# New order of the first loads and casts, the last stores on another queue, and background products dealt out to attention pairs by VectorE's load

## The chip, the cores and the metric

One Trainium2 chip, all eight cores, one program that runs on each with its own data. A core has five engines with queues of their own: TensorE (PE, matrix products; PEld is its weight load), VectorE (DVE), ScalarE (ACT), GpSimd (POOL) and SyncE (SP, which here only issues DMAs). Each engine runs its instructions in the order in which the program lists them and waits on semaphores, so an instruction that waits holds up all that stand behind it. The time is that of the slowest core, in device microseconds (us). The profile is one execution on its slowest core, core 2.

## The reference

A transformer block on x of 2 x 8192 x 2048, float32, with attention and a gated MLP side by side on the same normalized input:

```python
xn = layernorm(x)
x = x + attn(xn, Wq, bq, Wk, bk, Wv, bv, Wo, bo) + ffn(xn, wq_gate, s_gate, wq_up, s_up, wq_down, s_down)

# attn: 16 heads of 128, 4 heads of K and V; rope on q and k; causal
scores = einsum('bhtd,bhTd->bhtT', q, k) / sqrt(128)
attn = (softmax(scores + causal_bias) @ v) @ Wo + bo
# ffn: weights are integers 0..255, W = (wq - 128) * scale[:, None]; hidden size 5632
gate, up = silu(xn @ Wg.T), xn @ Wu.T
ffn = (gate * up) @ Wd.T
```

## The kernel before

Four cores share a batch entry; each computes every fourth token, 2048 rows, as four quarters of 512. Every core computes K and V of all 8192 tokens itself. All products are bfloat16 tiles of 128 x 128 weights against up to 512 columns.

**Stages.** (1) Start: the 512 rows of the core's first quarter come as four tiles `x` (0 to 3), are normalized (VectorE `stat`, GpSimd `newt` for the reciprocal root, ScalarE `norm`), turned by TensorE (`T`) and copied by ScalarE (`te`) to `xnT`. Then `NPRE` gate and up products (`G`, `U`; 16 matmuls each) run while the first 512 tokens for K and V (tiles 4 to 7) are prepared the same way, and the K and V weights are loaded in 16 pieces (`wkvl`) and cast by ScalarE (`wkvc`). (2) 16 chunks of K and V, with the gate and up products of quarter 0 between them, all but the last `NPOST`. (3) Those last ones and the Q products of quarter 0. (4) Per quarter 16 heads ("units") of attention. (5) The last output projection (`O`, 16 products).

**Attention.** A unit of quarter q has 8q + 8 pairs of key blocks. For pair n TensorE multiplies (`S`, 2 matmuls), ScalarE takes the exponential (`exp`, into one of four buffers `pb`), and VectorE adds it to the running sum of the softmax (`acc`). Two pairs later TensorE does `AV`. The first 8q pairs are full, 512 columns; the last 8 cross the diagonal: VectorE masks them (`mask`), and they narrow from 512 to 64 columns. Then VectorE folds the sum (`uend`), and three small TensorE steps (`L`, `RT`, `RB`) with VectorE work between them (`rec`, `rTe`, `feat`) scale the unit's result. Pair n's `exp` waits for `acc` of pair n - 4, since it writes the same buffer.

**Background products.** Between the `S` and `AV` steps TensorE runs the rest of the quarter's work, gate, up, down, Q of the next quarter and O of the one before, in pieces of four matmuls. Their weights come as integers in raw buffers and are cast half by VectorE (`cA`), half by ScalarE (`cB`) into three buffers `wbf`; results are finished by ScalarE (`tanh`, `qev`) and VectorE (`a`, `gu`, `qrope`, `rev`).

**What sets the order.** `make_plan` steps through TensorE's program with a clock `p.t` of its own guesses (0.222 us a matmul) and puts every other engine's instructions into lists with a due time; each list is sorted by that time, and the engines then run it in order. How much background lies between the attention steps is decided by TensorE's time alone:

```python
att_done += dur
fill(b0 + (total - b0 - reserve) * att_done / att_total)
```

so a full pair gets eight times the background of one with 64 columns. The order of the start comes from constants in the same function:

```python
sk = 7.5 + 3.9 * tau if tau < 4 else max(nk - 13.0, before + 8.0)
p.on(p.sp, 13.0 + 1.8 * i, "wkvl", i)
p.on(p.act, 33.0 + 2.0 * i, "wkvc", i)
```

The output of a D or O product is loaded to `res` (SP), added to (`rev`, VectorE) and stored (`rst`, GpSimd's queue); the load of `res` m + 4 waits for store m.

## Time and profile before

| what | value |
|---|---|
| median of 3 runs | 4183.37 us (4074.5 to 4601.53) |
| the profiled execution | 4074.11 us, span of its slowest core 4072.6 us |
| spans of the eight cores | 4045.4 to 4072.6 us |
| TensorE busy | 3829.7 us, 94% of the span |
| VectorE, ScalarE busy | 2848.3 us (70%), 2304.9 us (57%) |
| mean granted TensorE clock, core 2 | 0.987 of full speed |

A busy TensorE is one with a matmul in its pipeline; the last matmul before a wait counts as busy for its whole latency, so that the stretch in which nothing new starts is longer than the idle time shows.

### The profile page before, as it was taken

The numbers are of one execution on the slowest core, as the hardware profiler recorded it, in microseconds if no ns is written. First come the engines' busy times: TensorE is split into PE (matmuls) and PEld (weight loads), VectorE is DVE, ScalarE is ACT, GpSimd is POOL, SyncE is SP. The second block draws the span as 40 slices with busy tenths as digits, with TensorE's granted clock in tenths as the row PEclk, the third lists the DMA queues.
The fourth block names the chain that finished last, engine by engine and source line by source line (L and its number), as shares of the span: only waits on it lengthen the run. The fifth ranks groups of instructions, "written<-read, shape, count | busy, mean of one in ns | idle before, by whom it ended". The sixth has DMA issues, their size and how long they took to land.

```text
span 4072.6 us, 73222 instructions; the slowest of 8 cores (4045.4 to 4072.6 us)
## 1 busy us (share of the span) xinstructions
PE 3829.7 (94%) x20108; PEld 1794.0 (44%) x20108; DVE 2848.3 (70%) x4381; ACT 2304.9 (57%) x2269; POOL 433.1 (11%) x812
## 2 busy tenths in 40 slices
PE   4999999999888999999999999999999999999997
PEld 2444444444434444444444444444444444444443
DVE  3666666646776666666767777777768888888871
ACT  5555555534443555555545666666546677776760
POOL 2344445400000100000000000000000000000001
PEclk9999999999999999999999999999999999999999
DMA  7444544365444863335445533344455533333546
GB/s 242 151 140 148 173 162 165 132 214 183 131 121 149 285 196 98 100 92 160 148 151 178 154 103 109 103 129 142 138 146 170 176 109 111 113 108 105 148 129 170
DMA packets 210693, 598.74 MB, mean 147 GB/s; under 512 B 24960, under 2 KB 24960, under 8 KB 197120
## 3 DMA queue, kind: packets, MB, share of 16 engines
q1 hardware_dynamic: 188352, 520.64, 42.4%
q0 software_dynamic: 21952, 73.42, 5.0%
q8 instruction: 182, 2.98, 0.3%
q14 instruction: 207, 1.70, 0.1%
HBM read 520.56 MB, written 73.40 MB: 146 GB/s over the span
## 4 chain that ended last, share of the span: by engine, by line
PE 72%; DVE 9%; issue 8%; ACT 4%; DMA 4%; POOL 2%; DVEq 1%; SPq 0%; ACTq 0%; POOLq 0%
PE P L1370 24%; PE P L1401 13%; PE P L1462 9%; PE P L1481 9%; PE P L1417 4%; PE P L1385 4%; PE P L1331 4%; PE P L1340 4%; ACT pb L1293 1%; DVE acc L1144 1%; PE P L1313 1%; DVE st L957 1%; DVE pb L1125 1%; POOL yb L878 1%; DMA kt_scr<-kout 1%
## 5 line engine op out<-in xcount | busy, mean ns | idle before, releaser
L1370 PE MATMUL P<-xnT,wbf 128*128 128x512 bf16 x5632 | 1397.9, 381 | 44.4 <-DVE feat L1187 22.1
L1293 ACT ACTIVATE pb<-P,ccol 128x1024 bf16<-128x1024 f32 x832 | 918.0, 1110 | 568.0 <-PE P L1462 526.3
L1144 DVE TENSOR_TENSOR acc<-acc,pb 128x1024 f32<-128x1024 f32 x720 | 881.2, 1224 | 315.3 <-ACT pb L1293 266.3
L1370 PEld LDWEIGHTS P<-xnT,wbf 128*128 128x128 bf16 x5632 | 535.1, 98 | 668.6 <-issue 86.2
L1401 PE MATMUL P<-guT,wbf 128*128 128x512 bf16 x2816 | 706.2, 384 | 10.2 <-DVE guT L1039 3.7
L1481 PE MATMUL P<-pb,kvb 128*128 128x512 bf16 (+14 forms) x2560 | 660.7, 340 | 49.1 <-DVE pb L1125 45.7
L1462 PE MATMUL P<-qT,kvb 128*128 128x512 bf16 (+7 forms) x2560 | 671.2, 344 | 8.6 <-ACT pb L1296 4.6
L1256 ACT ACTIVATE wbf<-raw,n 128x2048 bf16<-128x2048 uint8 (+1 forms) x304 | 538.8, 1774 | 239.6 <-PE P L1370 110.0
L1296 ACT ACTIVATE pb<-P,ccol 128x896 bf16<-128x896 f32 (+6 forms) x448 | 299.9, 683 | 295.7 <-PE P L1462 230.1
L1401 PEld LDWEIGHTS P<-guT,wbf 128*128 128x128 bf16 x2816 | 265.6, 98 | 304.9 <-issue 24.2
L1147 DVE TENSOR_TENSOR acc<-acc,pb 128x896 f32<-128x896 f32 (+6 forms) x448 | 310.1, 692 | 110.0 <-DVE pb L1125 107.0
L1481 PEld LDWEIGHTS P<-pb,kvb 128*128 128x128 bf16 x2560 | 242.1, 98 | 322.6 <-issue 75.2
L1462 PEld LDWEIGHTS P<-qT,kvb 128*128 128x128 bf16 x2560 | 246.4, 98 | 287.6 <-issue 31.4
L1020 DVE TENSOR_SCALAR wbf<-raw 128x2048 bf16<-128x2048 uint8 (+1 forms) x304 | 327.9, 1080 | 31.5 <-PE P L1401 12.0
L924 POOL DMA_DIRECT2D z_scr<-res x64 | 34.5, 540 | 2474.1 <-DVE res L1195 1947.7
L1417 PE MATMUL P<-feat,wbf 128*128 128x512 bf16 x1024 | 252.4, 382 | 16.1 <-DMA wbf<-wo_scr 9.9
L1385 PE MATMUL P<-xnT,wbf 128*128 128x512 bf16 x1024 | 247.0, 381 | 9.9 <-DVE feat L1187 4.0
L1340 PE MATMUL P<-wkv_s,xc 128*128 128x512 bf16 x1024 | 231.5, 379 | 0.0
L1331 PE MATMUL P<-xc,wkv_s 128*128 128x512 bf16 x1024 | 224.9, 381 | 3.2 <-ACT xc L1230 3.2
L1027 DVE SCALAR_TENSOR_TENSOR aa<-tt,P 128x512 f32<-128x512 f32 x176 | 120.3, 684 | 101.2 <-ACT tt L1263 100.4
L1263 ACT ACTIVATE tt<-P,hsg 128x512 f32<-128x512 f32 x176 | 120.4, 684 | 123.7 <-PE P L1370 121.8
L1039 DVE SCALAR_TENSOR_TENSOR guT<-P,gsc,aa 128x512 bf16<-128x512 f32 x176 | 131.6, 748 | 64.4 <-PE P L1370 62.0
(103 smaller groups left out, 2809.1 us busy)
## 6 DMA issues: line engine op xcount, KB each, us to landing
raw<-wgu SPq DMA_DIRECT2D x176, 512.0 KB, 4.3
kvb<-kt_scr SPq DMA_DIRECT2D x320, 256.0 KB, 3.3
kvb<-v_scr SPq DMA_DIRECT2D x320, 256.0 KB, 3.9
xb<-x_perm SPq DMA_DIRECT2D x64, 1024.0 KB, 5.7
raw<-wd SPq DMA_DIRECT2D x128, 352.0 KB, 3.9
wbf<-wq_scr SPq DMA_DIRECT2D x48, 512.0 KB, 4.6
wbf<-wo_scr SPq DMA_DIRECT2D x48, 512.0 KB, 5.7
raw<-wq_t SPq DMA_DIRECT2D x16, 1024.0 KB, 8.5
```

Of the source, the lines that this page charges most:

```text
L1020: e.tensor_scalar(out=wbf[n % 3][:, 0:w], in0=src[:, 0:w], scalar1=-128.0, scalar2=None, op0=ALU.add).then_inc(s_cA, 1)
L1144: e.tensor_tensor(out=acc[:], in0=acc[:], in1=pb[n % 4][:], op=ALU.add).then_inc(s_acc, 1)
L1256: e.activation(out=wbf[n % 3][:, a:w], in_=src[:, a:w], func=AF.Identity, bias=n128[:]).then_inc(s_cB, 1)
L1293: e.activation(out=pb[n % 4][:], in_=SB[n % 2], func=AF.Exp, scale=EXPS, bias=ccol[q % 2][:, h:h + 1]).then_inc(s_e, 1)
L1331: kmm = e.matmul(out=BK[use % 2], lhsT=wkv3[:, dt, g * 128:(g + 1) * 128], rhs=xc3[:, dt, :], start=(dt == 0), stop=(dt == 15))
L1340: vmm = e.matmul(out=BK[2 + j % 2], lhsT=xc3[:, dt, t4 * 128:(t4 + 1) * 128], rhs=wkv3[:, dt, 512:1024], start=(dt == 0), stop=(dt == 15))
L1370: gmm = e.matmul(out=BK[b], lhsT=wbf[it % 3][:, wo_ + dt * 128:wo_ + (dt + 1) * 128], rhs=xnT3[:, dt, :], start=(dt == 0), stop=(dt == 15))
L1385: qmm = e.matmul(out=BK[b], lhsT=wbf[it % 3][:, dt * 128:(dt + 1) * 128], rhs=xnT3[:, dt, :], start=(dt == 0), stop=(dt == 15))
L1401: dmm = e.matmul(out=BK[b], lhsT=wbf[it % 3][:, hh * 128:(hh + 1) * 128], rhs=gu3[:, ht, :], start=(ht == 0), stop=(ht == 43))
L1417: omm = e.matmul(out=BK[b], lhsT=wbf[it % 3][:, ft * 128:(ft + 1) * 128], rhs=feat[(16 * q + ft) % QF][:], start=(ft == 0), stop=(ft == 15))
L1462: smm = e.matmul(out=SB[n % 2][:, h * 512 + c0:(h + 1) * 512], lhsT=kvb[blk % 3][:, ko:ko + 128], rhs=qT[U % QR][:, c0:512], start=True, s ...
L1481: amm = e.matmul(out=BK[4 + U % 2][:, cc0:512], lhsT=kvb[blk % 3][:, ko:ko + 128], rhs=pb[n % 4][:, h * 512 + cc0:(h + 1) * 512], start=(i ...
```

## The change

**Start.** `NPRE` goes from 10 to 12. A written-out list `FIRST_LOADS` puts the first 31 loads of SP in one row ahead of all others: the four x tiles, then weights, K and V weight pieces and x tiles mixed, and the rope table last. The due times of `stat`, `norm` and the casts of tiles 0 to 7 come from tables. The 16 `wkvc` casts are dealt out in turn to VectorE (even) and ScalarE (odd), with a semaphore each. The first three `cB` casts of ScalarE get later due times. ScalarE runs a one-column exponential (`warm`) ahead of its program.

On ScalarE, at the start of its program, these rows stood before (`xnb` is a normalized tile, `xnT` the copies of the turned tile, `wbf<-raw` a cast of a gate-up weight, `wkv_s` one of the K and V weights):

```order
L1213 ACTIVATE xnb_107<-xb_104,nmr_101,rstd_98 128x2048
L1230 COPY xnT<-P 128x8x128 x2
L1213 ACTIVATE xnb_108<-xb_105,nmr_102,rstd_99 128x2048
L1256 ACTIVATE wbf_45<-raw_0_109,n_64 128x2048
L1230 COPY xnT<-P 128x8x128 x2
L1256 ACTIVATE wbf_46<-raw_1_110,n_64 128x2048
L1213 ACTIVATE xnb_107<-xb_106,nmr_103,rstd_100 128x2048
L1256 ACTIVATE wbf_47<-raw_2_111,n_64 128x2048
L1230 COPY xnT<-P 128x8x128 x2
L1213 ACTIVATE xnb_108<-xs_123,nmr_101,rstd_98 128x2048
L1230 COPY xnT<-P 128x8x128 x2
```

and now:

```order
L1256 ACTIVATE warm<-n_64 128x1
L1264 ACTIVATE xnb_108<-xb_105,nmr_102,rstd_99 128x2048
L1281 COPY xnT<-P 128x8x128 x2
L1264 ACTIVATE xnb_109<-xb_106,nmr_103,rstd_100 128x2048
L1281 COPY xnT<-P 128x8x128 x2
L1264 ACTIVATE xnb_108<-xb_107,nmr_104,rstd_101 128x2048
L1284 CAST wkv_s<-wkvf_126 128x1024
L1281 COPY xnT<-P 128x8x128 x2
L1264 ACTIVATE xnb_109<-xs_124,nmr_102,rstd_99 128x2048
L1284 CAST wkv_s<-wkvf_128 128x1024
L1281 COPY xnT<-P 128x8x128 x2
L1307 ACTIVATE wbf_45<-raw_0_110,n_64 128x2048
```

The three gate-up casts have gone behind the fourth tile; two casts of K and V weights stand between the tiles in their place.

Further down ScalarE's row, where tiles 4 to 7 for K and V are normalized and copied to `xc`, it stood before (`wbf_45` is here the seventh gate-up weight, `tt` the activation of a gate product):

```order
L1230 COPY xc<-P 128x8x128 x2
L1233 CAST wkv_s<-wkvf_124 128x1024
L1233 CAST wkv_s<-wkvf_125 128x1024
L1213 ACTIVATE xnb_107<-xb_106,nmr_101,rstd_98 128x2048
L1256 ACTIVATE wbf_45<-raw_0_109,n_64 128x2048
L1233 CAST wkv_s<-wkvf_126 128x1024
L1230 COPY xc<-P 128x8x128 x2
```

and now, from the normalizing of tile 6 on:

```order
L1264 ACTIVATE xnb_108<-xb_107,nmr_102,rstd_99 128x2048
L1307 ACTIVATE wbf_45<-raw_0_110,n_64 128x2048
L1284 CAST wkv_s<-wkvf_126 128x1024
L1314 ACTIVATE tt<-P,hsg 128x512
L1281 COPY xc<-P 128x8x128 x2
L1264 ACTIVATE xnb_109<-xb_105,nmr_103,rstd_100 128x2048
L1307 ACTIVATE wbf_46<-raw_1_111,n_64 128x2048
L1284 CAST wkv_s<-wkvf_128 128x1024
L1281 COPY xc<-P 128x8x128 x2
```

The cast of the seventh weight now stands ahead of the copies of tile 4 (the first `xc` row of this piece), and that of the eighth ahead of those of tile 5.

**Background.** Each pair gets a share by what it asks of VectorE (`helper`), less what TensorE's own work on the pair covers. The background of a quarter stays the same, and so does its order; in quarter 0 a unit holds 43.7 background matmuls on the mean before and after, in quarter 3 136. Counted over the 14 inner units of each quarter, the matmuls between the full pairs go from 94.3 to 40.0 (quarter 1), 117.1 to 58.9 (quarter 2) and 114.0 to 60.9 (quarter 3); those among the eight diagonal pairs from 57.4 to 111.7, 34.6 to 92.9 and 22.3 to 75.4.

On TensorE, at the end of a unit in quarter 3 (`qT` against `kvb` is an S step, `pb` against `kvb` an AV step, the others are background), it stood before:

```order
L1462 MATMUL P<-qT_148,kvb_178 128x64 x2
L1481 MATMUL P<-pb_172,kvb_178 128x192
L1481 MATMUL P<-pb_172,kvb_178 128x160
L1462 MATMUL P<-qT_131,kvb_176 128x512 x2
L1370 MATMUL P<-xnT,wbf_45 128x512 x4
L1481 MATMUL P<-pb_173,kvb_178 128x128
L1481 MATMUL P<-pb_173,kvb_178 128x96
L1462 MATMUL P<-qT_131,kvb_176 128x512 x2
```

and now:

```order
L1513 MATMUL P<-qT_148,kvb_177 128x64 x2
L1421 MATMUL P<-xnT,wbf_46 128x512 x16
L1532 MATMUL P<-pb_173,kvb_177 128x192
L1532 MATMUL P<-pb_173,kvb_177 128x160
L1421 MATMUL P<-xnT,wbf_46 128x512 x4
L1421 MATMUL P<-xnT,wbf_47 128x512 x16
L1513 MATMUL P<-qT_149,kvb_178 128x512 x2
L1532 MATMUL P<-pb_174,kvb_177 128x128
L1532 MATMUL P<-pb_174,kvb_177 128x96
```

Thirty-six background matmuls stand between the last S step of the unit and the first of the next one, where there were none.

**End.** The last 16 stores go from GpSimd's queue to SP's, with four semaphores of their own, and stand there between the loads of the O weights. Every load of `res` is put 2.5 us later in the plan.

```diff
-NPRE = 10
+NPRE = 12
+FIRST_STAT = [9.0, 12.7, 16.3, 20.0, 33.0, 41.5, 53.5, 62.0]
+FIRST_NORM = [16.0, 20.0, 24.5, 28.5, 41.0, 49.5, 61.0, 69.5]
+FIRST_CAST = [28.2, 25.5, 28.9, 30.9, 34.5, 36.5, 43.0, 44.7,
+              48.3, 49.8, 55.0, 56.6, 63.3, 65.0, 68.5, 70.2]
+FIRST_LOADS = [("x", 0), ("x", 1), ("x", 2), ("x", 3), ("w", 0), ("wkvl", 0), ("wkvl", 1),
+               ("wkvl", 2), ("wkvl", 3), ("w", 1), ("x", 4), ("wkvl", 4), ("wkvl", 5), ("w", 2),
+               ("x", 5), ("wkvl", 6), ("wkvl", 7), ("w", 3), ("wkvl", 8), ("wkvl", 9), ("x", 6),
+               ("wkvl", 10), ("wkvl", 11), ("w", 4), ("x", 7), ("wkvl", 12), ("wkvl", 13),
+               ("w", 5), ("wkvl", 14), ("wkvl", 15), ("tab", 0)]
...
     for i in range(16):
-        p.on(p.sp, 13.0 + 1.8 * i, "wkvl", i)
-        p.on(p.act, 33.0 + 2.0 * i, "wkvc", i)
+        p.on(p.act if i % 2 else p.dve, FIRST_CAST[i], "wkvc", i)
+    for k, load in enumerate(FIRST_LOADS):
+        p.on(p.sp, -10.0 + 0.01 * k, *load)
...
-                p.on(p.pool, p.t + 1.0, "rst", m)
+                p.on(p.sp if kind == "O" and q == 3 else p.pool, p.t + 1.0, "rst", m)
                 if m + 4 < len(RES):
-                    p.on(p.sp, p.t + 4.0, "res", m + 4)
+                    p.on(p.sp, p.t + 6.5, "res", m + 4)
...
+        def helper(n):
+
+            U, i = PAIRS[n]
+            t = 0.15 + 2.1 * (512 - pair_c0(n)) / 1000.0
+            if i >= 8 * q:
+                t += 0.46
+            if i == unit_pairs(U) - 1:
+                t += 4.6
+            return t
+
+        use = (sum(helper(n) for n in pairs) + 0.35 * total) / (att_total + total)
+
+        def share(n):
+
+            return max(0.05, helper(n) - use * 4 * (512 - pair_c0(n)) / 512 * MM)
...
-            att_done += dur
-            fill(b0 + (total - b0 - reserve) * att_done / att_total)
+            share_done += share(n) / 2
+            fill(b0 + (total - b0 - reserve) * share_done / share_total)
...
-        cast[n] = max(used[n - 3] + 0.15, cast[n - 1] + 0.01) if n >= 3 else 21.5 + 2.0 * n
+        cast[n] = max(used[n - 3] + 0.15, cast[n - 1] + 0.01) if n >= 3 else (
+            28.3, 32.0, 40.6)[n]
         if not plain(n):
             p.on(p.dve, cast[n], "cA", n)
-            p.on(p.act, cast[n], "cB", n)
+            p.on(p.act, cast[n] + ((5.3, 7.0, 0.1)[n] if n < 3 else 0.0), "cB", n)
...
+                elif kind == "rst":
+                    rk, q, dt = RES[n]
+                    e.wait_ge(s_rev, n + 1)
+                    e.dma_start(out=outT[dt * 128:(dt + 1) * 128, q * 512:(q + 1) * 512],
+                                in_=res[n % 4][:]).then_inc(s_fst[n % 4], 16)
...
+                elif kind == "wkvc":
+                    e.wait_ge(s_wkl[n % 4], 16 * (n // 4 + 1))
+                    e.tensor_copy(out=wkv3[:, n, :], in_=wkvf[n % 4][:]).then_inc(s_wkc[0], 1)
...
+            e.activation(out=warm[:], in_=n128[:], func=AF.Exp)
```

## Rows read from the trace of the kernel before

**Rows 1.** The page: the span, and its part 1, busy time.

```profile
span 4072.6 us, 73222 instructions; the slowest of 8 cores (4045.4 to 4072.6 us)
...
PE 3829.7 (94%) x20108; PEld 1794.0 (44%) x20108; DVE 2848.3 (70%) x4381; ACT 2304.9 (57%) x2269; POOL 433.1 (11%) x812
```

**Rows 2.** Busy time by stretch; the first row names the columns.

```profile
core 2: us, PE busy (x) PEld busy (x) DVE busy (x) ACT busy (x) POOL busy (x), PEclk, DMA share, GB/s
0.00:113.00 113.00, 54.87 (x290) 27.80 (x291) 46.07 (x98) 65.69 (x54) 23.85 (x68) 0.90 0.76 235
...
980.00:1283.00 303.00, 253.80 (x1475) 123.06 (x1474) 225.34 (x480) 140.24 (x176) 5.94 (x11) 0.93 0.42 122
1283.00:2110.00 827.00, 802.45 (x4135) 372.49 (x4134) 554.85 (x856) 437.99 (x437) 27.64 (x51) 1.00 0.50 156
2110.00:3022.00 912.00, 878.73 (x4441) 404.64 (x4440) 672.93 (x920) 546.61 (x536) 17.42 (x32) 1.00 0.45 134
3022.00:3955.00 933.00, 897.74 (x4451) 410.16 (x4450) 762.06 (x947) 656.45 (x626) 15.81 (x29) 1.00 0.45 131
3955.00:4073.00 118.00, 94.78 (x431) 41.38 (x429) 22.60 (x33) 7.34 (x5) 10.79 (x20) 0.93 0.61 163
```

**Rows 3.** Waits of TensorE over the whole span: total, times, longest.

```profile
PE P L1481 <- DVE pb L1125: 45.7, 61, 2.4
...
PE P L1370 <- DVE feat L1187: 22.1, 27, 2.0
...
PE P L1417 <- DMA wbf<-wo_scr: 9.9, 4, 4.0
```

**Rows 4.** Timeline of ScalarE at the start: start, duration, what, [idle before it].

```profile
16.99 1.28 ACT L1213 ACT_TABLE_LOAD   x1 [16.99 <-POOL rstd L891]
18.29 2.09 ACT L1213 ACTIVATE xnb<-xb,nmr,rstd 128x2048 bf16<-128x2048 f32 x1
...
23.55 2.10 ACT L1213 ACTIVATE xnb<-xb,nmr,rstd 128x2048 bf16<-128x2048 f32 x1
25.55 2.00 ACT L1256 ACTIVATE wbf<-raw,n 128x2048 bf16<-128x2048 uint8 x1
...
36.81 2.13 ACT L1213 ACTIVATE xnb<-xs,nmr,rstd 128x2048 bf16<-128x2048 f32 x1
```

**Rows 5.** Timeline of TensorE: the first gate and up products, the first K products.

```profile
42.36 16.24 PE L1370 MATMUL P<-xnT,wbf 128*128 128x512 bf16 x64 [1.31 <-ACT xnT L1230]
...
112.58 15.28 PE L1331 MATMUL P<-xc,wkv_s 128*128 128x512 bf16 x64 [3.21 <-ACT xc L1230]
```

**Rows 6.** Timeline of TensorE in quarter 3: background, then an S step.

```profile
3317.83 1.03 PE L1370 MATMUL P<-xnT,wbf 128*128 128x512 bf16 x4
3318.69 0.59 PE L1462 MATMUL P<-qT,kvb 128*128 128x512 bf16 x2
```

**Rows 7.** Waits of VectorE in 980 to 1283, quarter 0.

```profile
DVE acc L1147 <- DVE pb L1125: 25.9, 106, 0.6
DVE pb L1125 <- ACT pb L1296: 16.3, 20, 2.1
```

**Rows 8.** VectorE in 3022 to 3955, by shape: count | busy, mean ns | idle before.

```profile
L1144 DVE TENSOR_TENSOR acc<-acc,pb 128x1024 f32<-128x1024 f32 x368 | 450.4, 1224 | 106.6 <-ACT pb L1293 76.4 <-DVE acc L1144 19.7 <-issue 3.4
L1020 DVE TENSOR_SCALAR wbf<-raw 128x2048 bf16<-128x2048 uint8 x43 | 52.3, 1218 | 0.0
L1039 DVE SCALAR_TENSOR_TENSOR guT<-P,gsc,aa 128x512 bf16<-128x512 f32 x44 | 32.9, 747 | 5.6 <-PE P L1370 5.6
L1027 DVE SCALAR_TENSOR_TENSOR aa<-tt,P 128x512 f32<-128x512 f32 x44 | 30.0, 681 | 0.6 <-ACT tt L1263 0.6
```

**Rows 9.** The chain that ended last, in 3980 to 4073.

```profile
3996.03 7.80 DMA outT<-res
```

**Rows 10.** Timeline of the last products and the last addition.

```profile
4013.65 18.90 PE L1417 MATMUL P<-feat,wbf 128*128 128x512 bf16 x80 [3.11 <-DMA wbf<-wo_scr]
...
4060.01 0.75 DVE L1200 SCALAR_TENSOR_TENSOR res<-P,cst,res 128x512 f32<-128x512 f32 x1 [2.70 <-PE P L1417]
```

50 lines of the change are left out of this document (30 added, 20 removed).

## The prediction

> **What bounds the kernel now.** The page comes first [rows 1]: TensorE is busy for 94% of the span, VectorE for 70%, so only what TensorE waits for can be won, and it waits for 243 us (4072.6 less 3829.7). The view by stretch then says where [rows 2]. The start, up to 113, has 58 us of idle TensorE and a granted clock of 0.90 on the mean; quarter 0 has 49 us in 303, at a clock of 0.93; quarters 1 to 3 have 24.6, 33.3 and 35.3 us, 93 in all, at full clock; the last 118 us have 23. The waits of TensorE name the releasers [rows 3]: AV steps wait 61 times for VectorE's mask, background products 27 times for `feat`, and four of the last O products wait for their weights. TensorE is the bound, and VectorE's queue is what it mostly waits for, except at both ends, where it is loads.
>
> The profiled execution took 4074.1 us, which the lowest of the three runs repeats to within 0.4; their median is 109 higher. My sum starts from 4074.1 and forecasts an execution like it. Differences under about 2% are what a measurement of this kernel can hardly tell from none.
>
> **The start.** Three casts of 2.0 us [rows 4] stood between the tiles on ScalarE, and its function table was loaded when the first tile was already waiting (at 16.99, 1.28 us). The warming instruction takes that load out of the way. With nothing between them one tile follows the other after 5.26 us (18.29 to 23.55), the two small casts fitting into the wait for the turned tile. So the fourth tile's `norm` starts at 16.99 + 3 x 5.26 = 32.8 instead of 36.81, and the first product, 5.55 later as today, at 38.3 instead of 42.36 [rows 4, 5]. From there the least that TensorE needs is 16.2 for the first four products (with their slow beginning, as in the row), 27.6 for eight more at 3.45 (four matmuls take 0.86 from start to start [rows 6]) and some 3.6 for turning tiles 4 to 7: the first K product at 85.7 instead of 112.58, with two products of 3.45 more done. That would be a gain of 26.9 + 6.9 = 33.8, the upper bound.
>
> I do not believe all of it, because of where the seventh gate-up weight stands. On SP it is behind all 31 listed loads, 21 MB with the constants. At the rate of the start's busy DMA (235 GB/s at a share of 0.76, so 309 at full [rows 2]) this is 68 us if SP never stops. But it stops: each piece of K and V weights waits for a cast four pieces earlier, those casts now stand in two queues between activations of running products, and I count a halt of 2 us near 51 and of up to 8 between 60 and 72. The seventh weight lands at about 80. On ScalarE its cast stands ahead of the copies of tile 4, the eighth's ahead of those of tile 5. TensorE can therefore not turn tile 5 before about 85, and each of the next three tiles costs 5 to 6 us more: first K product at about 102. The gain is 112.6 - 102 + 6.9 = **17** (10, if three tiles take 8 us each, to 34). The cover of the longer product run is that of the loads; where they are late, tiles 4 to 7 are next.
>
> **Quarter 0.** Here VectorE is the longer engine. It is busy for 225 of 303 us [rows 2] and is held at least 25.9 more between its own mask and sum [rows 7]; TensorE's work is 16 units of 43.7 x 0.216 + 4.5 x 0.863 = 13.3, or 213 us. The change removes no VectorE instruction. What it can win is at most VectorE's other 52 us, of which 16.3 is waiting for exponentials of pairs that TensorE brought late [rows 7]; the rest is in many small waits. Removing background from between the first pairs brings these sooner, but the same background then stands between the last S step and the next unit. I take a fifth of the 52, **11** (0 to 30).
>
> **Quarters 1 to 3.** The diagonal pairs are where VectorE falls behind; the question is what full pairs lose. Quarter 3 by parts of a unit: full pairs, before, TensorE 24 x 0.863 + 114 x 0.216 = 45.3; VectorE 23 sums of 1.224 = 28.2 and 114/32 gate-up pairs of 1.218 + 0.681 + 0.747 = 2.65 [rows 8], 9.4, together 37.6. Diagonal pairs: TensorE 3.9 + 22.3 x 0.216 = 8.7; VectorE, whose whole unit is 762/16 = 47.6 [rows 2], 10.0, and 1.9 for eight gaps of 0.24 (25.9 over 106 [rows 7]). The longer of each: 45.3 + 11.9 = 57.2, and a unit takes 933/16 = 58.3. After: full pairs TensorE 20.7 + 13.2 = 33.9, VectorE 28.2 + 5.0 = 33.2 before the scaling of the last unit and the gaps between dependent sums (19.7 us of them in the quarter [rows 8]) are counted, so rather 36; diagonal TensorE 20.2, VectorE about 16. That is 54.1 if VectorE keeps up, 56.2 if it does not, and then stalls like those of today on top. Quarter 3 changes one bottleneck for another; quarters 1 and 2, whose full pairs are fewer and whose VectorE is busy 67% and 74%, can win more. Of the 93 us idle I take three tenths, **28**. Bounds: 80 if nearly all goes, and a loss of 36 if full pairs in quarter 3 run 2.3 us longer per unit (36.2 against 33.9) and the diagonal part gives nothing back.
>
> **The end.** Four O products waited 9.9 us for weights [rows 3], whose loads stand on SP behind loads of `res` that wait for stores; one such store took 7.80 [rows 9]. A later `res` lets the weight go first, and the store loses the hop to GpSimd. But now SP itself waits for the addition before it issues a store, with weight loads queued behind it; a weight is issued when its buffer comes free and has two products, 6.9 us, to land. I take 8 of the 9.9. From the last addition (4060.01 + 0.75) to the end of the span are 11.8 us [rows 1, 10]; issue by SP saves perhaps 3. Together **11** (0 to 17). What the rows show of the shared path is the 7.80 for a store of 256 KB with loads in flight. If each store then took longer by what the 512 KB ahead of it need, 1.7 us as an estimate at 309 GB/s, half of the 8 would come back and the sum would be 4011.
>
> All else is covered: the eight `wkvc` casts moved to VectorE lie in stretches in which it is idle (46 of 113 busy [rows 2]), and the later `res` loads still have a whole D product of 44 matmuls before their addition.
>
> **Sum.** 4074.1 - 17 - 11 - 28 - 11 = **4007** (-1.6%).
>
> **Rivals.** Everything covered (0.24): loads never halt, quarter 0 wins 30, quarters 1 to 3 most of their idle time. Bounds together: 34 + 30 + 80 + 17 = 161; a likely middle of such a case 120, 3954. For it: VectorE's wait for exponentials in quarter 0, 61 waits for masks. Against: 33.2 against 33.9.
>
> VectorE holds the full pairs (0.20): with 4 `pb` buffers the exponential of pair n waits for the sum of n - 4, the S step of n + 2 for that, so TensorE idles there and quarters 0 to 3 win nothing; 4074.1 - 17 - 11 = 4046, range 4030 to 4065. For it: the sums above, and that quarter 0 has the same work as before for VectorE. Against: background lies there still, and the diagonal part now has 4 us of slack per unit.
>
> Slower (0.05): the 36 background matmuls, 7.8 us, at a unit's end starve VectorE. It has the last sums and the fold there, some 3 us; if no backlog and no cast filled the rest, it would idle up to 5 us in each of the 32 units of quarters 0 and 3, where its total is close to TensorE's: 4074.1 - 28 + 160 = 4206. It turns into a loss from 0.9 us a unit on (28/32), and passes 2% at 3.4. Against it: casts of the weights that the burst frees fall into the burst.
>
> The start doesn't move (0.05): SP's halts grow until the seventh weight lands past 90. Then only the two added products are won, 7 instead of 17: 4017, within the forecast's range.
>
> **How the numbers follow.** Forecast 0.46, its own range 3985 to 4035. Under 3992.6 (2% faster) lie the first rival and a quarter of the forecast's range: 0.36. Over 4155.6 lies the slower rival: 0.05. The rest is 0.59. For 8 in 10 the range leaves out the lower half of the first rival, the slower one and the edge of the second: 3950 to 4060.
>
> **What would show it.** The first product near 38 and the first K product near 102, with the seventh weight's cast just before the copies of tile 4. Quarter 0 near 292 of 303, with VectorE's waits for exponentials shorter. Fewer waits of AV for masks, and new waits of S or of ScalarE's exponentials for VectorE's sum in the full pairs of quarter 3. No wait of over 2 us for weights in the last 16 products. I am wrong if full pairs in quarter 3 become VectorE's throughout, if K starts at 86, or if the last products still wait for loads.

## The result and the profile after

The changed kernel's median is 4060.31 us (4054.3 to 4580.56, 6 runs) against 4131.06 of the kernel before (4074.47 to 4601.53, 6 runs). The ratio is 0.9956, 95% interval 0.9936 to 0.9975: a gain, of 0.4% and not of 1.6%. The medians hold executions in which one die ran at a lower clock; all ratios, and all stage times below, are of undisturbed dies, so 0.9956 x 4074.1 = 4056 is the figure to set beside the forecast of 4007. The profiled execution took 4056.57 us, 17.5 less than the one before.

The page of the changed kernel, span and busy time: every engine has as much work as before, and TensorE still waits for 235 us [rows 1].

```profile
span 4055.0 us, 73232 instructions; the slowest of 8 cores (4039.8 to 4055.0 us)
...
PE 3819.7 (94%) x20108; PEld 1786.7 (44%) x20108; DVE 2849.0 (70%) x4389; ACT 2293.8 (57%) x2262; POOL 429.6 (11%) x796
```

The view by stretch of the changed kernel, cut at the same events as before [rows 2]:

```profile
core 1: us, PE busy (x) PEld busy (x) DVE busy (x) ACT busy (x) POOL busy (x), PEclk, DMA share, GB/s
0.00:111.00 111.00, 59.93 (x322) 30.87 (x323) 53.14 (x107) 61.22 (x49) 23.68 (x68) 0.94 0.77 244
974.00:1280.00 306.00, 253.71 (x1475) 120.74 (x1474) 226.15 (x481) 139.92 (x176) 7.19 (x12) 0.94 0.42 121
1280.00:2113.00 833.00, 803.55 (x4138) 372.39 (x4137) 552.36 (x854) 439.48 (x437) 27.68 (x50) 0.99 0.51 155
2113.00:3014.00 901.00, 873.08 (x4439) 403.36 (x4438) 670.08 (x921) 547.39 (x536) 17.42 (x32) 1.00 0.46 135
3014.00:3946.00 932.00, 894.95 (x4450) 407.37 (x4448) 763.18 (x949) 649.82 (x626) 15.81 (x29) 1.00 0.45 131
3946.00:4055.00 109.00, 93.59 (x431) 40.72 (x428) 21.48 (x31) 7.34 (x5) 2.16 (x4) 0.95 0.60 176
```

Quarter 2 lost 11 us and the end 9; quarter 3 stands where it stood, quarters 0 and 1 are some us longer, and the start, two more products included, is 2 shorter. Over the whole span TensorE's waits for masks halved as intended [rows 3], but S steps, which before had waited 5.4 us for exponentials in all, now waited 18.7. Before:

```profile
PE P L1462 <- ACT pb L1296: 4.6, 10, 1.0
...
PE P L1462 <- ACT pb L1293: 0.8, 2, 0.6
```

And now:

```profile
PE P L1421 <- DVE feat L1237: 23.9, 27, 2.4
PE P L1532 <- DVE pb L1175: 22.2, 33, 2.7
PE P L1513 <- ACT pb L1344: 18.7, 32, 1.5
...
PE P L1468 <- DMA wbf<-wo_scr: 5.2, 5, 2.1
```

This explains quarter 3, where the waits for masks fell from 18.1 to 8.4 us and those of S steps grew from 1.7 to 12.1. It doesn't explain the other two: in quarter 0 masks were waited for as long as before (14.2 and 13.9 us), and in quarter 1 the longest wait is one of S steps for keys and values, 8.6 us against 2.1 before.

On VectorE in quarter 3, by shape, the sums of full pairs (L1194) hardly wait for exponentials any more, 5.2 us against 76.4 [rows 8]: they stand back to back, so VectorE is full there. But the first sum of a unit (L1191; L1141 before) now finds VectorE idle for 43.8 us in all, where it had been 5.9. First the row of before, then the two of now:

```profile
L1141 DVE TENSOR_TENSOR acc<-pb,pb 128x1024 f32<-128x1024 bf16 x16 | 19.5, 1221 | 5.9 <-ACT pb L1293 5.9
```

```profile
L1194 DVE TENSOR_TENSOR acc<-acc,pb 128x1024 f32<-128x1024 f32 x368 | 450.5, 1224 | 52.9 <-DVE acc L1194 39.0 <-ACT pb L1344 5.2 <-DVE pb L1175 3.9
...
L1191 DVE TENSOR_TENSOR acc<-pb,pb 128x1024 f32<-128x1024 bf16 x16 | 19.6, 1225 | 43.8 <-ACT pb L1344 43.8
```

What happens at a unit's end, TensorE's timeline of the changed kernel in quarter 3: after the last S step of a unit (3117.13) come 16, 4, 12 and 8 background matmuls, with one AV step among them, and the next unit's first S step stands at 3126.34, 9.2 us later.

```profile
3117.13 0.22 PE L1513 MATMUL P<-qT,kvb 128*128 128x64 bf16 x2
3117.19 3.62 PE L1421 MATMUL P<-xnT,wbf 128*128 128x512 bf16 x16
3120.64 1.03 PE L1468 MATMUL P<-feat,wbf 128*128 128x512 bf16 x4
3121.51 0.32 PE L1532 MATMUL P<-pb,kvb 128*128 128x192 bf16 x2
3121.66 2.75 PE L1468 MATMUL P<-feat,wbf 128*128 128x512 bf16 x12
3124.62 1.89 PE L1421 MATMUL P<-xnT,wbf 128*128 128x512 bf16 x8 [0.20 <-DVE wbf L1069]
3126.34 0.59 PE L1513 MATMUL P<-qT,kvb 128*128 128x512 bf16 x2
```

VectorE's timeline at the same place: it has done the fold, a cast and a residual by 4.69 us before the first sum of the next unit, which opens the stretch in which it is the longer engine.

```profile
3124.52 0.75 DVE L1250 SCALAR_TENSOR_TENSOR res<-P,cst,res 128x512 f32<-128x512 f32 x1
3129.96 1.23 DVE L1191 TENSOR_TENSOR acc<-pb,pb 128x1024 f32<-128x1024 bf16 x1 [4.69 <-ACT pb L1344]
```

At the start, TensorE's timeline [rows 5]: the first product came near the forecast, the first K product did not.

```profile
39.67 15.96 PE L1421 MATMUL P<-xnT,wbf 128*128 128x512 bf16 x64 [1.31 <-ACT xnT L1281]
...
110.58 4.73 PE L1382 MATMUL P<-xc,wkv_s 128*128 128x512 bf16 x21 [3.27 <-ACT xc L1281]
```

SP's timeline shows three holes, 42.88 to 55.05, 56.42 to 66.29 and 69.84 to 76.86. Each ends when a piece of K and V weights may at last be loaded. The seventh gate-up weight is issued at 78.58.

```profile
42.88 0.71 SPq L819 DMA_DIRECT2D xb<-x_perm  x1
55.05 0.80 SPq L824 DMA_DIRECT2D wkvf<-wkv  x2
56.00 0.33 SPq L853 DMA_DIRECT2D raw<-wgu  x1
56.42 1.41 SPq L819 DMA_DIRECT2D xb<-x_perm  x1
66.29 3.39 SPq L824 DMA_DIRECT2D wkvf<-wkv  x2
69.84 0.33 SPq L853 DMA_DIRECT2D raw<-wgu  x1
76.86 1.09 SPq L824 DMA_DIRECT2D wkvf<-wkv  x2
...
78.58 0.88 SPq L853 DMA_DIRECT2D raw<-wgu  x1
```

VectorE's timeline shows what SP waits for: the cast of an earlier piece (L1020, 0.69 us), which stands in VectorE's queue behind other work. In the second hole that is the cast of a gate-up weight (L1069) that itself waits for its load: the load of the fifth gate-up weight, issued at 56.00, landed at 64.3, its cast ran at 64.39, the piece's at 65.53, and SP went on at 66.29. Here loads wait for casts that wait for loads. In the first hole the piece's cast ran at 54.28, behind two gate-up casts, a tile's statistics and the results of the first products, of which VectorE had to wait for one until 46.16; in the third at 76.10, behind another tile's statistics and a gate-up cast at 74.97.

```profile
54.28 0.69 DVE L1020 CAST wkv_s<-wkvf 128x1024 bf16<-128x1024 f32 x1
...
64.39 1.23 DVE L1069 TENSOR_SCALAR wbf<-raw 128x2048 bf16<-128x2048 uint8 x1 [7.82 <-DMA raw<-wgu]
65.53 0.69 DVE L1020 CAST wkv_s<-wkvf 128x1024 bf16<-128x1024 f32 x1
...
88.91 1.23 DVE L1069 TENSOR_SCALAR wbf<-raw 128x2048 bf16<-128x2048 uint8 x1 [5.58 <-DMA raw<-wgu]
```

### The profile page after: what moved, and what is told of

Read it like the earlier page. It is cut to its first block, busy times and chain, and to the rows that moved or that the text cites. A ratio compares the mean times of both kernels' runs of the same rounds, so it can differ in the third digit from the quotient of the medians.

```text
span 4055.0 us, 73232 instructions; the slowest of 8 cores (4039.8 to 4055.0 us)
## 1 busy us (share of the span) xinstructions
PE 3819.7 (94%) x20108; PEld 1786.7 (44%) x20108; DVE 2849.0 (70%) x4389; ACT 2293.8 (57%) x2262; POOL 429.6 (11%) x796
## 4 chain that ended last, share of the span: by engine, by line
PE 64%; DVE 13%; issue 10%; DMA 4%; ACT 4%; POOL 3%; DVEq 1%; SPq 0%; ACTq 0%; POOLq 0%
PE P L1421 22%; PE P L1452 12%; PE P L1513 8%; PE P L1532 7%; DVE acc L1194 5%; PE P L1436 4%; PE P L1468 4%; PE P L1391 3%; PE P L1382 3%; ACT pb L1344 2%; POOL yb L923 1%; DVE st L1003 1%; DMA kt_scr<-kout 1%; PE P L1364 1%; DMA outT<-res 1%
## 5 line engine op out<-in xcount | busy, mean ns | idle before, releaser
L1421 PE MATMUL P<-xnT,wbf 128*128 128x512 bf16 x5632 | 1364.4, 380 | 44.0 <-DVE feat L1237 23.9
L1344 ACT ACTIVATE pb<-P,ccol 128x1024 bf16<-128x1024 f32 x832 | 903.3, 1111 | 396.9 <-PE P L1513 261.2
L1194 DVE TENSOR_TENSOR acc<-acc,pb 128x1024 f32<-128x1024 f32 x720 | 881.3, 1224 | 123.5 <-DVE acc L1194 60.7
L1452 PE MATMUL P<-guT,wbf 128*128 128x512 bf16 x2816 | 687.8, 383 | 17.6 <-DVE rT L1225 8.5
L1513 PE MATMUL P<-qT,kvb 128*128 128x512 bf16 (+7 forms) x2560 | 670.9, 344 | 29.4 <-ACT pb L1344 18.7
L1197 DVE TENSOR_TENSOR acc<-acc,pb 128x896 f32<-128x896 f32 (+6 forms) x448 | 310.0, 692 | 109.8 <-DVE pb L1175 107.6
L1069 DVE TENSOR_SCALAR wbf<-raw 128x2048 bf16<-128x2048 uint8 (+1 forms) x304 | 328.0, 1080 | 64.1 <-PE P L1452 35.8
L1436 PE MATMUL P<-xnT,wbf 128*128 128x512 bf16 x1024 | 246.4, 381 | 15.2 <-DVE feat L1237 5.6
```

The costliest lines, as they stand in the source:

```text
L1069: e.tensor_scalar(out=wbf[n % 3][:, 0:w], in0=src[:, 0:w], scalar1=-128.0, scalar2=None, op0=ALU.add).then_inc(s_cA, 1)
L1194: e.tensor_tensor(out=acc[:], in0=acc[:], in1=pb[n % 4][:], op=ALU.add).then_inc(s_acc, 1)
L1344: e.activation(out=pb[n % 4][:], in_=SB[n % 2], func=AF.Exp, scale=EXPS, bias=ccol[q % 2][:, h:h + 1]).then_inc(s_e, 1)
L1421: gmm = e.matmul(out=BK[b], lhsT=wbf[it % 3][:, wo_ + dt * 128:wo_ + (dt + 1) * 128], rhs=xnT3[:, dt, :], start=(dt == 0), stop=(dt == 15))
L1436: qmm = e.matmul(out=BK[b], lhsT=wbf[it % 3][:, dt * 128:(dt + 1) * 128], rhs=xnT3[:, dt, :], start=(dt == 0), stop=(dt == 15))
L1452: dmm = e.matmul(out=BK[b], lhsT=wbf[it % 3][:, hh * 128:(hh + 1) * 128], rhs=gu3[:, ht, :], start=(ht == 0), stop=(ht == 43))
```

## The experiments

All stage times in us, worked out from the traces as medians over the cores. Start is up to the first K product, K+V from there to the last V matmul, a quarter from its first S step to the next quarter's (quarter 3 to its last AV step), end from there to the span's end. The stage between V and quarter 0 took about 140 in all kernels and is left out. Where the last column says "one execution", no ratio is given. The end scatters most: among the twelve kernels that issue the last stores as the changed one does, it takes 104.8 to 111.7.

| kernel | start | K+V | q0 | q1 | q2 | q3 | end | ratio to before (95%) |
|---|---|---|---|---|---|---|---|---|
| before | 110.1 | 724.2 | 345.3 | 785.1 | 909.7 | 930.7 | 109.0 | 1 |
| changed | 109.8 | 720.6 | 346.1 | 792.5 | 900.9 | 930.9 | 106.8 | 0.9956 (0.9936 to 0.9975) |
| old sharing | 107.7 | 722.5 | 347.8 | 785.8 | 911.4 | 929.9 | 108.8 | 0.9981 (0.9965 to 0.9997) |
| earlier weights | 92.6 | 723.3 | 344.1 | 790.2 | 900.8 | 931.0 | 111.7 | 0.9933 (0.9911 to 0.9955) |
| casts to ScalarE | 107.5 | 720.5 | 343.1 | 786.5 | 900.8 | 931.2 | 107.2 | 0.9962 (0.9948 to 0.9977) |
| shares spread (cores 4 to 7) | 108.1 | 720.2 | 331.2 | 790.1 | 894.9 | 911.0 | 111.1 | 0.9896 (0.9848 to 0.9943) |
| half sums | 107.5 | 721.8 | 345.1 | 781.9 | 885.8 | 907.7 | 105.3 | one execution |
| less at the last pair | 109.2 | 720.8 | 336.2 | 789.8 | 899.5 | 908.1 | 106.2 | one execution |
| none at the first pair | 109.2 | 718.9 | 344.9 | 798.1 | 903.1 | 929.6 | 106.6 | one execution |
| stores by GpSimd | 109.6 | 720.5 | 344.8 | 786.4 | 900.5 | 931.0 | 109.5 | 0.9969 (0.9955 to 0.9982) |
| both corrections | 92.4 | 721.8 | 332.2 | 790.7 | 894.3 | 911.1 | 106.1 | 0.9829 (0.9815 to 0.9843) |
| both, later res | 92.5 | 723.6 | 330.9 | 790.7 | 894.3 | 911.1 | 108.3 | 0.9834 (0.982 to 0.9848) |
| both, old quarter 1 | 93.9 | 722.7 | 331.6 | 786.0 | 894.3 | 911.2 | 104.8 | 0.981 (0.9779 to 0.984) |
| both, flatter | 93.8 | 720.0 | 335.6 | 790.8 | 892.1 | 909.9 | 107.8 | 0.9805 (0.978 to 0.983) |

My theory after the result was twofold: at the start, SP's holes; in the quarters, that the background gathered at a unit's end keeps VectorE from its work. The rivals: that VectorE simply has too much work in full pairs or in quarter 0, that the waits are ScalarE's, or that the order of loads and stores decides.

**The sharing taken back.** Everything else as changed; the edit stands at both places where the share is counted.

```diff
-            share_done += share(n) / 2
-            fill(b0 + (total - b0 - reserve) * share_done / share_total)
+            share_done += dur
+            fill(b0 + (total - b0 - reserve) * share_done / att_total)
```

> The changed kernel with background dealt out by TensorE's time again: only the new start and the new end remain. From the trace after, the four attention quarters together (ends of the quarters included) went from 1747 + 1225 us before to about 2 us less: quarter 0 +2.6, quarter 1 +5.5, quarter 2 -10.6, quarter 3 -0.5. Theory A (the share only moves the bottleneck from the diagonal pairs to the full ones, since VectorE's work per unit is the same): this kernel takes 4057 to 4062, within 0.2% of the changed one, with quarter 2 back near 868 and quarter 1 near 744. Rival (the share does help, and something of the new start or end costs it in the quarters): over 4070.

Measured: 4071.22 us, 0.9981. By stages the sharing is worth 10.5 us in quarter 2, costs 6.7 in quarter 1, and moves quarters 0 and 3 by 1.7 and 1.0 only. The other edits together are worth 0.2% (0.03 to 0.35%). As a whole the run lies between the two expectations, and its interval overlaps the changed kernel's; only the stages tell the two apart.

**The first weights earlier.** The sixth to the ninth gate-up weight are put into the list of first loads, ahead of its last pieces, the casts of the pieces are put earlier in the two queues, and tiles 6 and 7 are normalized later. The three are changed together.

```diff
-FIRST_NORM = [16.0, 20.0, 24.5, 28.5, 41.0, 49.5, 61.0, 69.5]
-FIRST_CAST = [28.2, 25.5, 28.9, 30.9, 34.5, 36.5, 43.0, 44.7,
-              48.3, 49.8, 55.0, 56.6, 63.3, 65.0, 68.5, 70.2]
+FIRST_NORM = [16.0, 20.0, 24.5, 28.5, 41.0, 49.5, 66.7, 71.5]
+FIRST_CAST = [28.2, 25.5, 28.9, 30.9, 34.5, 36.5, 35.6, 36.9,
+              40.65, 41.2, 43.0, 45.0, 48.0, 55.0, 55.2, 58.7]
...
-               ("wkvl", 10), ("wkvl", 11), ("w", 4), ("x", 7), ("wkvl", 12), ("wkvl", 13),
-               ("w", 5), ("wkvl", 14), ("wkvl", 15), ("tab", 0)]
+               ("wkvl", 10), ("wkvl", 11), ("w", 4), ("w", 5), ("wkvl", 12), ("x", 7), ("w", 6),
+               ("wkvl", 13), ("wkvl", 14), ("w", 7), ("wkvl", 15), ("w", 8), ("tab", 0)]
...
-        if n < 6:
+        if n < 9:
             continue
```

> The changed kernel with another order of the first loads and casts: the K and V casts 6 to 11 stand ahead of activations that they used to follow, gate-up weights 5 to 9 are loaded among the last K and V pieces instead of behind them, and tiles 6 and 7 are normalized after the sixth and seventh weight's casts. Theory L (SyncE's halts behind casts made the weights late: 12 us near 43 to 55, 7 near 70 to 77): first K product at 88 to 94 instead of 110.6, time 17 to 22 us lower, about 4036. Rival D (the loads of the start are at the DMA's own rate and can't land sooner): first K product over 104, time within 6 us.

Measured: 0.9933, and the first K product at 92 to 94 on all eight cores (105 to 112 as changed). SP's waits for VectorE's casts of pieces between 40 and 92, first the changed kernel:

```profile
SPq L823 <- DVE wkv_s L1020: 26.4, 3, 11.4
```

then the one with the earlier weights, and under it, from the view by stretch, its start with the DMA share at 0.88 against 0.77:

```profile
SPq L823 <- DVE wkv_s L1020: 2.2, 2, 1.4
```

```profile
0.00:93.50 93.50, 55.27 (x320) 28.97 (x320) 52.73 (x106) 61.36 (x49) 25.75 (x68) 1.00 0.88 285
```

SP does not halt for less time in all: its waits for VectorE's casts of gate-up weights rose from 3.4 to 21.2 us, and all its waits between 40 and 92 come to 43.4 us against 42.3. But the seventh weight is now ahead of the long ones, issued at 54.85 in place of 78.58:

```profile
54.85 0.51 SPq L853 DMA_DIRECT2D raw<-wgu  x1
```

The start's theory holds: what stood behind the halts, not the rate of the loads, set the first K product. Which of the three alterations does it is not shown. The whole gained less than the 17 to 22 us that were expected: by the ratios some 9 us, with intervals that overlap, since the K and V stage and the end were longer (by 2.7 and 4.9).

**Casts moved from VectorE to ScalarE** in quarter 0, where the forecast called VectorE the longer engine.

```diff
-                        w = 2048 if wk == "G" else 1408
+                        w = 2048 if wk == "G" else 256 if q == 0 else 1408
...
-                        a, w = (2048, 4096) if wk == "G" else (1408, 2816)
+                        a, w = (2048, 4096) if wk == "G" else (256 if q == 0 else 1408, 2816)
```

> The changed kernel with the down weights of quarter 0 cast almost whole by ScalarE (2560 of 2816 columns, before 1408); VectorE casts 256. In quarter 0 that takes some 17 us of 226 from VectorE and gives ScalarE, busy 140 of 306, some 20. Theory A (VectorE's own work is the bound of quarter 0): its stretch falls from 306 to 288 to 292, time about 4040. Rival B (the order of TensorE's steps and their latencies is the bound): 303 to 306, time unchanged; if ScalarE's longer casts hold up exponentials, over 308.

Measured: quarter 0 in 343.1 against 346.1. The stretch of quarter 0 with its end, first of the changed kernel, then of this one: VectorE has 15 us less to do, ScalarE 27 more, and the time falls by 3. Had that amount been the bound, 14 to 18 us were expected. ScalarE's longer casts may have given a part back: VectorE's masks waited 26.2 us for exponentials against 18.4. A run further down, with less background at the last pair, tells more.

```profile
976.00:1322.00 346.00, 293.45 (x1683) 138.59 (x1681) 248.97 (x528) 152.38 (x189) 8.81 (x15) 0.95 0.46 134
```

```profile
976.00:1319.00 343.00, 288.17 (x1655) 137.74 (x1686) 234.14 (x530) 179.56 (x190) 8.52 (x15) 0.96 0.47 135
```

**The shares of a unit spread.** Three alterations of `helper` at once.

```diff
-            if i >= 8 * q:
+            if i < 8 * q:
+                t = 1.39 if i else 0.0
+            else:
                 t += 0.46
             if i == unit_pairs(U) - 1:
-                t += 4.6
+                t += 2.0
+            if 2 <= i < 5:
+                t += 0.87
```

> The changed kernel with another estimate of VectorE's load: a full pair counts 1.39 us, the first pair of a unit nothing, and the 4.6 us at the last pair are split into 2.0 there (folding) and 2.6 over the third to fifth pair of the next unit (scaling). The burst among the last pairs of a unit falls from 38 to 53 matmuls to 17 to 26, and 7 to 16 stand between the third to fifth pair. Theory A1 (the burst starves VectorE: its first sum of a unit waits 43.8 us in quarter 3 and 34.1 in quarter 2 for exponentials): these waits halve, quarter 3 falls from 932 to 910 to 920 and quarter 2 by 5 to 15, time 4025 to 4040. Rival A2 (full pairs run at VectorE's pace anyway, sum after sum with 0.17 us between them): the idle time moves, quarter 3 stays at 928 to 935 and the time within 6 us.

Measured: 0.9896; quarter 3 in 911.0 (20 less), quarter 0 in 331.2 (15 less), quarter 2 in 894.9 (6 less). Where the background stands does cost what quarters 0 and 3 were to gain; the runs on the last and on the first pair, further down, take the alterations apart.

**Half of each full sum left out.** The running sum of a full pair in quarters 1 to 3 adds 512 of 1024 columns.

```diff
-                        e.tensor_tensor(out=acc[:], in0=acc[:], in1=pb[n % 4][:],
+                        e.tensor_tensor(out=acc[:, 0:512], in0=acc[:, 0:512],
+                                        in1=pb[n % 4][:, 0:512],
```

> The changed kernel with one thing left out: in the three later quarters the running sum of a full pair adds only the first 512 of its 1024 columns (so half of the denominators' sum is missing). That takes some 0.55 us off each of VectorE's 1.22 us additions, with no other instruction moved. If the full pairs run at VectorE's pace, the fourth quarter falls from the changed kernel's 932 us to about TensorE's own budget, 16 units of 33.9 us for the full part and 20 to 22 us for the diagonal part: 865 to 900 us, and the third quarter from 900 to under 880. If TensorE's waits in the full pairs come from ScalarE's exponentials or from the order alone, the fourth quarter stays at 920 us or more.

Measured: quarter 3 in 907.7, between the two marks, quarter 2 in 885.8. VectorE by shape in quarter 3: a sum takes 691 ns in place of 1224, 368 of them 196 us less, and they wait for exponentials again, 145.5 us as against 5.2.

```profile
L1194 DVE TENSOR_TENSOR acc<-acc,pb 128x512 f32<-128x512 f32 x368 | 254.4, 691 | 163.9 <-ACT pb L1345 145.5 <-DVE acc L1194 7.3 <-DVE pb L1175 3.9
...
L1191 DVE TENSOR_TENSOR acc<-pb,pb 128x1024 f32<-128x1024 bf16 x16 | 19.6, 1225 | 43.0 <-ACT pb L1345 43.0
```

So VectorE did hold the full pairs of the changed kernel; its idle time at a unit's start (43.0) is still there, and the quarter is nevertheless 23 us shorter. It also shows the ceiling: with 196 us of VectorE's work gone, quarter 3 wins 23 us and no more, since TensorE itself has 887 us of work in the 906.

```profile
2989.00:3895.00 906.00, 887.44 (x4437) 408.76 (x4436) 579.32 (x948) 648.23 (x625) 15.71 (x28) 1.00 0.45 134
```

**Less background at the last pair,** one number. The quarter's background stays the same, so what is taken from the last pair goes to the others.

```diff
-                t += 4.6
+                t += 2.0
```

> The changed kernel with the share of a unit's last pair cut (4.6 becomes 2.0) and nothing else altered, so that a shorter run of background stands at the unit's end. If that run is what starves VectorE, quarter 3 with its end falls from 931 us by half or more of the 20 us that all three alterations together gave (to 911 to 921 us), and quarter 0 from 346 us to 331 to 338 us. If the background of the unit's first pair is what keeps VectorE from its work, quarter 3 stays at 926 us or more; quarter 0, in which every pair is a diagonal one, may then still fall.

Measured: quarter 3 in 908.1, under the 911 to 921 that were expected, and quarter 0 in 336.2. In quarter 3 that is all that halving the sums gave, without touching VectorE's work. The same place on TensorE's timeline: 8, 4 and 8 matmuls, 4.5 us from the last S step of a unit to the next unit's first.

```profile
3110.78 0.22 PE L1513 MATMUL P<-qT,kvb 128*128 128x64 bf16 x2
3110.84 1.89 PE L1468 MATMUL P<-feat,wbf 128*128 128x512 bf16 x8
3112.57 0.32 PE L1532 MATMUL P<-pb,kvb 128*128 128x192 bf16 x2
3112.72 1.03 PE L1468 MATMUL P<-feat,wbf 128*128 128x512 bf16 x4
3113.58 1.89 PE L1421 MATMUL P<-xnT,wbf 128*128 128x512 bf16 x8
3115.31 0.59 PE L1513 MATMUL P<-qT,kvb 128*128 128x512 bf16 x2
```

By stretch, quarter 0 with its end and quarter 3: VectorE busy as before to 0.1 us (249.0 and 763.2), the time 10 and 23 us shorter.

```profile
982.00:1318.00 336.00, 292.48 (x1684) 141.53 (x1683) 249.01 (x529) 152.91 (x189) 8.09 (x15) 0.94 0.46 138
...
3005.00:3913.00 908.00, 889.07 (x4445) 409.14 (x4444) 763.25 (x949) 652.38 (x626) 15.80 (x29) 1.00 0.45 134
```

So both quarters become shorter with VectorE's work as it was. VectorE's idle time in quarter 3, on the mean of the 14 inner units of the profiled core, says where the gain lies. Before it was 10.3 us a unit, 0.3 of them between the last S step of the unit and the first of the next; in the changed kernel 10.2, with 2.25 there; in this run 8.7, with 0.94 there. So of the 1.5 us a unit that this run takes out of VectorE's idle time, 1.3 lie at the unit's end. Of the 17 matmuls that it takes from there, 13 now stand between the full pairs, and no run takes the one without giving the other: the shorter run at the end and the better cover of the full pairs are one alteration, and only the place of the idle time speaks for the first.

**No background at the first pair** in quarters 1 to 3, the last pair as changed.

```diff
+            if q and i == 0:
+                t = 0.0
             if i == unit_pairs(U) - 1:
                 t += 4.6
```

> The changed kernel with no background at a unit's first pair in the three later quarters, and nothing else altered; the last pair keeps its 4.6. If the background between the first scores of a unit and the next is what keeps VectorE waiting at the unit's start (43.8 us in 14 waits in quarter 3), quarter 3 with its end falls from 931 us to 911 to 921 us. If the run at the unit's end does it, quarter 3 stays at 926 us or more. Quarter 0 is not altered: 344 to 349 us.

Measured: quarter 3 in 929.6, 1.3 less, and quarters 1 and 2 are 5.6 and 2.2 longer. Of the two, it is the run at the unit's end and not the background between the first scores.

**The last stores by GpSimd again.**

```diff
-                p.on(p.sp if kind == "O" and q == 3 else p.pool, p.t + 1.0, "rst", m)
+                p.on(p.pool, p.t + 1.0, "rst", m)
...
+                    done = s_rst if n < NRST else s_fst
                     e.dma_start(out=dst[dt * 128:(dt + 1) * 128, q * 512:(q + 1) * 512],
-                                in_=res[n % 4][:]).then_inc(s_rst[n % 4], 16)
+                                in_=res[n % 4][:]).then_inc(done[n % 4], 16)
```

> The changed kernel with the sixteen last stores issued by GpSimd again, as in the kernel before, and all else as changed. If the stores' engine is what shortened the end from 118 to 110 us (GpSimd takes some 0.5 us from the eviction to the store, the sync engine 0.03 us), the end is 115 to 119 us again and the whole 5 to 9 us longer than the changed kernel's. If the end is set by the transfers themselves (the DMA engines are 0.9 busy or more from the fifth to the last slice but eight), or by what else lies in it, it stays at 107 to 112 us.

Measured: 109.5 us on the median of the cores, 108.4 to 116.7, against 106.8 as changed (103.9 to 109.7) and 109.0 before (107.0 to 118.1). That lies in the 107 to 112 that were expected if the stores' engine is not what sets the end. Neither the end, which scatters as much between kernels with the same stores, nor the whole, 0.9969 with an interval that overlaps the changed kernel's, tells the two apart. One part of the end does: from the last addition on VectorE to the end of the span it is 11.4 to 12.1 us on the eight cores with GpSimd's stores, 11.4 to 12.0 in the kernel before, and 9.3 to 10.0 as changed. So the stores' engine is worth 2.1 us. From issue to landing a store took longer on SP's queue: the medians of the eight cores are 5.9 to 6.8 us, 6.3 on the mean, against 4.8 to 6.5, 5.6 on the mean, from GpSimd in this run (6.0 in the kernel before). By the turn-taking between queues that the Trainium skill tells ("DMA: Bandwidth & Descriptors", "Queues, rings and completion order") the prediction had put the difference at 1.7 us; it is 0.7 or less, so the direction agrees and the size doesn't. No run here shows that the turns are the cause.

**Both corrections together:** the earlier weights and the spread shares.

> The changed kernel with the two corrections that were each tried alone: the first weights loaded ahead of the last halves of the key and value weights, and the background's shares of a unit spread (first pair none, last pair 2.0 in place of 4.6, 2.6 over the third to the fifth pair, every other full pair equal). If the two act in different stages and add, the start is 92 to 95 us, quarter 0 with its end some 331 us, quarter 3 some 911 us, and the whole 3990 to 4010 us, a ratio to the kernel before of 0.978 to 0.984. If what the start gains is given back in the key and value stage or at the first weights of quarter 0, 4010 to 4030 us.

Measured: 4003.51 us, 0.9829. Start 92.4, quarter 0 332.2, quarter 3 911.1: by stages they add, and nothing is given back.

**The residual's load later,** on top of both.

```diff
-                    p.on(p.sp, p.t + 6.5, "res", m + 4)
+                    p.on(p.sp, p.t + (6.5 if q == 3 and kind == "O" else 11.5), "res", m + 4)
```

> As the run with both corrections, and the loads of the residual issued 11.5 us after their product in place of 6.5 us, except in the last stretch. In the changed kernel the sync engine stands behind such a load until a store of 12 us has landed, and the keys and values of the next pairs wait behind it: TensorE lost 7 to 12 us to that in quarter 1. If that order is the cause, quarter 1 with its end falls from some 790 us to 780 to 785 us and the whole by 5 to 10 us. If the transfers themselves are late (the queues are full), the order of the loads changes nothing: within 3 us of the run with both corrections.

Measured: 0.9834, quarter 1 unchanged to 0.1 us. A miss, and one that could not answer: in the changed kernel S steps waited 4.4 to 9.7 us for keys and values on the cores, in the run with both corrections 0.6 on a single core. The spread shares had taken the wait away already, and quarter 1 was only 1.8 us shorter for it.

**Quarter 1 shared by TensorE's time,** on top of both.

```diff
-            share_done += share(n) / 2
-            fill(b0 + (total - b0 - reserve) * share_done / share_total)
+            share_done += share(n) / 2 if q != 1 else dur
+            fill(b0 + (total - b0 - reserve) * share_done / (share_total if q != 1 else att_total))
```

> As the run with both corrections (the first weights earlier, the shares spread), with quarter 1 alone given back its background by TensorE's time. With the old sharing quarter 1 with its end took 785 to 787 us, by VectorE's load 789 to 793 us. If the two quarters are independent, quarter 1 takes 785 us and the whole 3 to 6 us less than the run with both corrections: 3996 to 4001 us. If the difference is made by loads and stores that stand in each other's way, whose order a quarter inherits from the one before, it is not had: within 3 us of the run with both corrections.

Measured: quarter 1 in 786.0, 4.7 less, as expected of two quarters that are independent; the whole, 0.981 (0.9779 to 0.984), is not told apart from 0.9829. The new sharing suits quarters 2 and 3, not quarter 1; why it costs there is open.

**Flatter still,** on top of both: 0.8 at the last pair, 0.76 at each of the third to the seventh.

> As the run with both corrections, with the last pair's share cut further (2.0 becomes 0.8) and spread over five pairs (the third to the seventh, 0.76 each) in place of three. In the run with both corrections TensorE is busy for 888 of the 909 us of quarter 3; 21 us of waits are left there, 23 in quarter 2, 26 in quarter 1. If the run of background at the unit's end still costs VectorE time, quarters 2 and 3 fall by 3 to 8 us each and the whole to 3988 to 3998 us. If the diagonal pairs now lack TensorE work to cover the unit's end on VectorE (the last fold and the reciprocals), they grow by as much: 4003 us or more.

Measured: quarters 2 and 3 win 2.2 and 1.2, less than the 3 to 8 that were expected, and quarter 0 loses 3.4. Nothing more is won. All four versions with both corrections beat the kernel before by 1.7 to 2.0% and the changed kernel by 1.2 to 1.5%.

## Why the prediction was wrong

The sign was right, the size was not: of 67 us forecast, 17.5 came. On the slowest core of each kernel the terms were:

| term | forecast | came | from |
|---|---|---|---|
| start | 17 | 6.5 | first K 2.0 earlier, and 4.5 in K+V with two products fewer |
| quarter 0 | 11 | -2.2 | 344.8 to 347.0 with its end |
| quarters 1 to 3 | 28 | 5.1 | -6.2, 10.7 and 0.6 |
| end | 11 | 8.4 | 118.1 to 109.7 |

**The step that failed most** is "Of the 93 us idle I take three tenths", with "a fifth of the 52" for quarter 0. The budgets beside it were sound: "33.2 against 33.9", "so rather 36", "54.1 if VectorE keeps up, 56.2 if it does not, and then stalls like those of today on top". The run with 2.0 at the last pair takes 908.1 / 16 = 56.8 us a unit. With so little between the two engines, VectorE could not afford to stand idle where its long stretch begins, and the term put that idle time at nothing. The mechanism that made it idle stood in the prediction, as the slower rival: the background at a unit's end starves VectorE, up to 5 us a unit. That rival was priced all or nothing (160 us, 0.05) and set aside because "casts of the weights that the burst frees fall into the burst". One cast did, and 4.69 us of idle time followed. At the size that the run with 2.0 at the last pair removes, 23 us over 16 units in quarter 3 and 10 in quarter 0, or 1.4 and 0.6 us a unit, it was a term of the sum. Without it, that run gives 9.1, -4.7, 10.2 and 22.6 us against the kernel before in quarters 0 to 3, 37 in all where 39 was forecast (quarter 1 still lost; why the new sharing costs there stays open). The rival "VectorE holds the full pairs" came true in quarter 3 with the new waits that it named, S steps for exponentials and ScalarE for sums, but as a result of this: with the same VectorE work and a shorter run at the unit's end the quarter is 23 us shorter.

**Quarter 0** failed in its reason too. "Here VectorE is the longer engine" is true of the totals, but 15 us less work for it gave 3, and the same work with the background placed otherwise gave 10: what the quarter gains it gains from where the background stands.

**The start.** The first tiles followed each other after 5.27 us as reckoned, from 18.33 in place of 16.99, since the first tile waited for its statistics and not for the table. The first product stood at 38.1 to 39.7 on the eight cores (forecast 38.3). The seventh weight was late: "a halt of 2 us near 51 and of up to 8 between 60 and 72" were three holes of 12, 9 and 7 us, and its cast ran at 88.9, where its landing was put at 80. From that cast to the first K product went 21.7 us, as forecast (22). So the term's one wrong number is SP's halts: I saw casts "in two queues between activations of running products" and not that a cast in VectorE's queue stands behind tiles' statistics and products' results and, in the second hole, behind a cast that waits for SP's own next load. "The start doesn't move" was nearer the truth than the forecast. The gain was there: the first K product 17 us earlier, in the run with the earlier weights.

**The end** came out near its number by luck, on the two slowest cores. The 118.1 us that I read were the longest end of eight; the others had 107 to 117. On the median of the cores the change is worth 2.2 us (109.0 to 106.8), and the 2.1 us that the stores' engine saves after the last addition, where 3 were taken, explain it all. The 8 us for the weights were not there to win: the waits for them fell from 9.9 to 5.2 between the two slowest cores, but the eight cores had 2.2 to 9.9 before and 1.2 to 5.4 now, with medians of 3.8 and 4.0.

**The range** ended at 4060, where the two failed terms lead: with start and quarters at what came, the sum is 4074.1 - 6.5 + 2.2 - 5.1 - 11 = 4054. It had covered quarters without a gain only through the rival "VectorE holds the full pairs" at 4046, which kept the start's 17.

## What to carry to other kernels

When work is moved away from one pair of steps, price the place where it lands: here two engines within 3 us of each other per unit lost 1.4 at the seam, and the quarter lost it with them; a rival mechanism that can occur in part belongs into the sum at a part of its price. Before counting on an earlier load, follow the queues in a circle: a load can wait for a cast that stands behind other work, even behind a cast that waits for a later load of the same queue. Halts that can't be avoided belong behind the loads that are needed first: with a few loads and casts further ahead the first K product came 17 us earlier, though SP halted as long. Read a term at all the cores, not at the slowest alone.
